# Moving a transpose and two copies within an attention loop's software pipeline

## The diff under test

The transposes of x1 go to bank 4 (bank 3 or 0 for the last tiles) and, but for one step, to a later place in TensorE's list: behind the first two masks and ahead of the keys and values of tile i+2. The queries' product, which writes bank 4, becomes a function of its own that waits for the copy of x1. On ScalarE the copy of x1 goes to the end of the step, and the denominators' copy behind the copy of the first chunk's probabilities. The transposes of queries and keys no longer wait for the copy of x1.

```diff
+        x1T_bank = lambda b: bank[4 if b < B - 4 else 3 if b < B - 1 else 0]
...
+            def queries(b):
+                if b >= 4:
+                    pe.wait_ge(act_x1_T, b - 3)
                 mm(latent_bank(b)[:, 0:QW], cqT[:, b % 2, :], wq_s[:], start=True, stop=True).then_inc(pe_queries, 1)
...
             def qk_transpose(b):
...
-                if b >= 3:
-                    pe.wait_ge(act_x1_T, b - 2)
...
             def out_project(b):
...
-                if 1 <= b < B - 1:
+                if b == B - 2:
                     pe.wait_ge(act_x1_T, b)
...
             def cross_transpose(b):
                 pe.wait_ge(dve_x1_normed, b + 1)
-                pe.wait_ge(act_keys_values, min(b + 4, B))
+                if b < B - 4:
+                    pe.wait_ge(dve_latents, b + 3)
+                if b == B - 4:
+                    pe.wait_ge(dve_x1, b + 2)
+                if b == B - 3:
+                    pe.wait_ge(act_x1_T, b)
                 for k in range(KD):
-                    last = tr(out_bank(b)[:, k * T:(k + 1) * T], xb[:, b % 2, k * 128:(k + 1) * 128], idf)
+                    last = tr(x1T_bank(b)[:, k * T:(k + 1) * T], xb[:, b % 2, k * 128:(k + 1) * 128], idf)
...
# TensorE's list, step i
-                if tiles(i - 2):
+                if i == B - 1:
                     cross_transpose(i - 2)
                 if tiles(i - 1):
                     weigh_values(n - 1)
...
                 if tiles(i + 1):
                     mask(i + 1, 0)
                     mask(i + 1, 1)
+                if tiles(i - 2) and i < B - 1:
+                    cross_transpose(i - 2)
                 if tiles(i + 2):
                     keys_values(i + 2)
+                    queries(i + 2)
...
# ScalarE's list, step i
                 exps(n)
                 if i == 0:
                     ctx_keys_out(1, 1)
-                if tiles(i - 2):
+                if i == B - 1:
                     x1T_out(i - 2)
-                if tiles(i - 1):
-                    rdT_out(i - 1)
-                if i == B - 1:
                     gates_out(1)
                 exps(n + 1)
                 prT_out(n)
+                if tiles(i - 1):
+                    rdT_out(i - 1)
                 exps(n + 2)
...
                 exps(n + 3)
                 prT_out(n + 2)
+                if tiles(i - 2) and i < B - 1:
+                    x1T_out(i - 2)
```

More of the change, by code:

```diff
@@ L647, in _ @@
             keys_values(0)
+            queries(0)
             latent_transpose(1)
@@ L652, in _ @@
             keys_values(1)
+            queries(1)
             pe.wait_ge(ld_table_b, 16)
@@ L1002, in x1T_out @@
                 copy(qx_s[:, b, XH:XH + KD, :].rearrange("p k t -> p (k t)"),
-                     bank[3 if b < B - 1 else 0][:, 0:D]).then_inc(act_x1_T, 1)
+                     x1T_bank(b)[:, 0:D]).then_inc(act_x1_T, 1)
             def gates_out(q):
```

## The computation

```python
# self-attention, 16 heads of 16, low-rank latents
cq  = layernorm(x @ W_dq, q_ln_w, q_ln_b)          # 128 wide
ckv = layernorm(x @ W_dkv, kv_ln_w, kv_ln_b)       # 170 wide
q = concat(cq @ W_uq,  rope(cq @ W_qr))            # 14 + 2 heads
k = concat((ckv @ W_ukv)[keys], rope(x @ W_kr));  v = (ckv @ W_ukv)[values]
x1 = x + softmax(causal(q @ k.T / 4)) @ v @ W_o.T
# cross-attention with 2 heads of 128: its queries are layernorm(x1)
x2 = x1 + cross(layernorm(x1), ctx)
out = x2 + experts(layernorm(x2))                  # top 2 of 16, and a shared expert
```

## Where the time went without the edit

| | |
|---|---|
| time, median of 3 runs | 308.15 us (304.18 to 308.17) |
| profiled execution: own time, span | 301.04 us, 299.2 us |
| busy share: PE, VectorE (DVE), ScalarE (ACT), GpSimd (POOL) | 85%, 54%, 40%, 31% |
| chain that ended last: PE, DVE, ACT, issue | 66%, 11%, 7%, 6% |
| a middle step (79.65 to 92.67 us) | 13.02 us; busy: PE 11.44, DVE 10.12, ACT 9.05, POOL 1.82 |
| transposes of probabilities, L541: idle just before them | 15.7 us, of which 13.6 behind ScalarE's copy L960 (1.58 us in the step at 79.65) |
| transposes of x1 (L583) in the step at 79.65 | 0.38 us |
| normalization of the latents, then rope on the keys (L1248 to L1220), same step | 85.35 to 86.54 us |

### One profiled run, no edit

The page is one execution under the profiler, slowest core; times in us unless marked ns, Lnnn a source line. Parts: engine busy times, 40 slices in busy tenths (PEclk is TensorE's granted clock), DMA queues, the critical chain, the costliest instruction groups (busy, mean ns, idle before and its releaser), DMA issues.

```text
span 299.2 us, 4947 instructions
## 1 busy us (share of the span) xinstructions
PE 253.0 (85%) x1528; PEld 171.8 (57%) x1528; DVE 161.6 (54%) x484; ACT 119.4 (40%) x444; POOL 92.7 (31%) x108
## 2 busy tenths in 40 slices
PE   2998787897979779798789998898988999999961
PEld 1564455555555546566568766575755565657650
DVE  2545556777787763223897489333342434244246
ACT  2246638668594775940324521121121221212210
POOL 3201010111111201010472005666756666764500
PEclk9999999999999999989999999999999999999996
DMA  7999876000000800000004000233223232322167
GB/s 225 271 306 372 259 166 148 7 2 2 2 0 2 275 0 2 1 2 0 0 0 137 7 0 3 56 89 100 91 70 90 90 96 83 102 77 66 70 196 242
DMA packets 20434, 27.74 MB, mean 93 GB/s; under 512 B 2672, under 2 KB 17402, under 8 KB 20410
## 3 DMA queue, kind: packets, MB, share of 16 engines
q1 hardware_dynamic: 15387, 17.77, 20.3%
q0 software_dynamic: 2976, 8.13, 9.1%
q10 hardware_dynamic: 2047, 1.54, 1.6%
HBM read 21.27 MB, written 6.16 MB: 92 GB/s over the span
## 4 chain that ended last, share of the span: by engine, by line
PE 66%; DVE 11%; ACT 7%; issue 6%; DMA 4%; POOL 2%; another core or an unknown queue 1%; SPq 0%; DVEq 0%; POOLq 0%; ACTq 0%
PE bank L859 13%; PE bank L852 6%; PE bank L541 5%; PE bank L502 4%; PE bank L475 4%; ACT pr_s L970 4%; PE bank L844 3%; PE bank L553 3%; PE bank L531 3%; PE bank L576 3%; PE bank L522 3%; PE bank L627 2%; DVE pr_s L1502 2%; DMA cv_s<-expert_out 2%; ACT prT L960 2%
## 5 line engine op out<-in xcount | busy, mean ns | idle before, releaser
L960 ACT ACTIVATE prT<-bank 128x512 f32<-128x512 f32 (+1 forms) x63 | 32.3, 513 | 80.3 <-PE bank L844 59.1
L970 ACT ACTIVATE pr_s<-bank,mx 128x128 f32<-128x128 f32 x128 | 46.2, 407 | 0.0
L852 PE MATMUL bank<-gu_s,bxT 128*128 x124 | 41.9, 460 | 0.0
L1508 DVE COPY by<-bank 128x256 f32<-128x256 f32 x31 | 13.2, 424 | 51.0 <-PE bank L859 42.1
L450 POOL DMA_INDIRECT expert_out<-by,prT x31 | 30.6, 988 | 24.3 <-issue 12.5
L445 POOL DMA_INDIRECT qx_s<-ffn_in,prT x31 | 30.3, 976 | 13.9 <-issue 8.8
L541 PE MATMUL bank<-tab,pr_s 128*128 128x128 f32 x128 | 20.5, 284 | 15.7 <-ACT prT L960 13.6
L859 PE MATMUL bank<-dn_s,prT 88*128 x124 | 32.2, 383 | 0.0
L970 ACT ACTIVATION_READ_ACCUMULATOR pr_s<-bank,mx 128x1 f32 x128 | 31.7, 247 | 0.0
L541 PEld LDWEIGHTS bank<-tab,pr_s 128*128 128x128 f32 x128 | 14.6, 143 | 22.1 <-ACT pr_s L970 16.5
L852 PEld LDWEIGHTS bank<-gu_s,bxT 128*128 128x128 f32 x124 | 21.2, 190 | 6.8 <-issue 0.2
(11 more groups left out here) (182 smaller groups left out, 451.0 us busy)
## 6 DMA issues: line engine op xcount, KB each, us to landing
gu_s<-in_w_gu SPq DMA_DIRECT2D x8, 704.0 KB, 9.1
dn_s<-in_w_dn SPq DMA_DIRECT2D x4, 704.0 KB
qx_s<-in_ctx_in SPq DMA_DIRECT2D x2, 512.0 KB, 10.0
ffn_in<-x_s SPq DMA_DIRECT2D x4, 256.0 KB, 2.5
cv_s<-expert_out SPq DMA_DIRECT2D x4, 256.0 KB, 3.9
gu_s<-expert_out SPq DMA_DIRECT2D x4, 256.0 KB, 5.5
out<-x_s ACTq DMA_DIRECT2D x8, 128.0 KB, 2.4
gu_s<-in_x_t SPq DMA_DIRECT2D x1, 768.0 KB, 12.5
```

Of the source, the lines that this page charges most:

```text
L852: last = mm(bank[2 + par][:, 0:2 * I], bxT[:, par, k, :], gu_s[:, k, bass.ds(e, 1), :], start=k == 0, stop=k == KD - 1)
L960: copy = lambda o, i: nc.scalar.activation(o, i, ACT.Copy)
L970: last = nc.scalar.activation(pr_s[:, n % 2, h, :], score_bank(n)[:, h * T:(h + 1) * T], ACT.Exp, bias=mx[:, n % 4, h:h + 1], accum_out=de ...
```

## On the chip

New time over old: 1.022, so slower.

Slower: 310.37 us against 304.28 us, medians of 10 runs each; ratio 1.022, 95% interval 1.0164 to 1.0277: slower beyond the noise, though not surely by 2%. The kernel before, at 308.15 us in its first three runs, came out lower in the later ones.

The account below looks back on a forecast made before the run. Bound by ScalarE's exps first, then TensorE to the next scores; the 1.0 us gain per middle tile goes to the latents' wait and moved transposes, so -1 to +1 us on 308.15: 307.5 us, range 303.5 to 309.5.

Parts of the forecast that it names:

- The gain: Middle tiles: two copies leave ScalarE's part, so TensorE's wait for the first probabilities' copy ends 1.0 us earlier.
- The denominators' copy: ScalarE: comes behind the first probabilities' copy, 85.26 instead of 84.14 us; VectorE's normalization goes from 84.61 to about 85.73.
- The latents: VectorE's latents with rope end about 87.25 us, not 86.54; TensorE waits until about 87.35, leaving 0.1 to 0.2 us gained.
- The step that failed: Middle tiles: the wait moves from one set of transposes to another, and they stay at about 13.0 us.
- The 0.3 us allowed for x1's transposes: Each tile with both copies: x1's two transposes now stand in the stretch that TensorE bounds, costing 0.3 us.
- The strongest surprise named: Normalizations catch up on idle VectorE, 0.8 us kept per tile, plus a low draw: 302 us; over 2% faster, chance 0.07.
- The level: Whole kernel: the sum was set on 308.15 us, with earlier runs 4 us apart and a low draw as likely after.

Follow-up runs that it names:

- second pair of profiles: The kernel before and the changed kernel, both unchanged, each profiled once more side by side: spans 302.8 and 310.4 us.
- two variants: Changed kernel with queries and keys copied out ahead of the normalization, ratio 1.0104; changed kernel with the denominators' copy ahead of the first probabilities' copy, ratio 1.0221.
- three other variants: Late denominators' copy alone in the kernel before, 1.0244; in the changed kernel, queries and keys copied out first, 1.0104, or denominators' copy one place earlier, 1.0221.

## Review

### Why the prediction was wrong

The forecast was no change, 307.5 us in a range of 303.5 to 309.5; the kernel took 310.37 us against 304.28 before, 2.2% longer.

- **The gain.** With two copies out of ScalarE's chain, TensorE's wait for the first probabilities was to end 1.0 us earlier in a step. It did: 5.80 us after the scores' start instead of 6.90.
- **The denominators' copy.** It was to move back by 1.1 us, and the attention's normalization on VectorE with it. It moved by 1.00 us, the normalization from 4.96 to 6.02 us.
- **The latents.** TensorE was to wait for them until almost the old point, leaving 0.1 to 0.2 us of the gain. They were transposed 0.23 us earlier than before. This step held as well.
- **The step that failed** is the next: that the wait merely moves to the latents and "middle tiles stay at about 13.0 us". It followed VectorE's list to the latents and stopped there. The next entry is the copying of the next tile's transposed queries and keys, and the output projection waits for it, because both use bank 3. That copying ended 8.53 us after the scores' start instead of 7.88, and the projection started 0.48 us later than before; this term was missing from the sum. The 0.3 us allowed for x1's transposes was right: 0.29 us came on top between the projection and the next scores, where they now stand. Together that is the 0.77 us by which a middle step grew, 13.02 to 13.79 us.
- **The other side of the range.** The strongest surprise named was a faster kernel; a longer step through VectorE's list was not among the rivals. The seventh step, which has no latents to wait for, also grew by 0.5 us through the same wait for the keys.
- **The level.** The forecast stood on 308.15 us, the median of three runs; ten runs gave 304.28.

The main cause of the slowdown is the late denominators' copy. Moved alone in the kernel before, it made the middle step 13.91 us and the kernel 2.4% slower (ratio 1.0244, 1.0096 to 1.0391). Put back alone in the changed kernel, with x1's transposes left in their new place, it brought the step to 13.14 us and the kernel to 0.7% above before (1.0073, 1.0018 to 1.0127). That the keys are the link was shown by copying the queries and keys out ahead of the attention's normalization on VectorE: the late denominators' copy stayed, TensorE's wait for the keys went, and the step was 13.14 us.

VectorE idled 1.38 to 1.40 us in every middle step ahead of the held-up normalization, while the queries and keys that it copies out two entries later were already transposed, or became so (in the step shown TensorE was done with them at 91.41 us, and VectorE began to copy them at 93.76). The Trainium skill says, in "TensorE: Matmul & The Clock Gate", section "Architectural detail: the array is 16× 32×32, not 1× 128×128", that ScalarE and VectorE take their queues strictly in order; the trace agrees: VectorE sat idle for another 0.91 us (to 92.32) with that copy ready behind the normalization.

Not all of the 2.2% is these waits. In a second pair of profiles, 7.6 us apart, the four middle steps and the seventh give 3.6 us at full clock. The second step gives 3.2 us, of which 0.6 to 0.9 is waiting by two variants that kept 2.4 GHz there (an estimate: 15.46 and 15.76 us against 14.84) and the rest goes with a stretch at 1.2 GHz. The part from the last scores on gives 2.0 us, 1.8 of them ahead of the choice of experts, at a mean clock of 0.93 against 0.97; the start took 1.3 us off. So in this pair some 4.2 to 4.5 us are waits, and about as much goes with the lower clock. Whether the change brings the lower clock in the second step is open: it was there in both traces of the changed kernel and in neither of the kernel before, but also in the trace with the denominators' copy put back, whose order in that step is the one before (17.6 us at a mean clock of 0.81), and in one of the three other variants.

### What to carry to other kernels

When a copy is moved back in one engine's list, follow what it releases through the whole list of the next engine, not only to the first entry that someone waits for: every later entry moves too, by the delay less the idle time that it uses up (here 1.06 us at the normalization and 0.65 at the keys), and the one with the least slack sets the price. The keys were ready 0.32 us ahead of the projection, of which 0.15 passes between their end and its start even when it waits for them; so 0.17 us of slack met a delay of 0.65, and 0.48 was lost. Two copies in one chain are two changes: moving the one whose result nobody needs soon (x1's transposes) cost 0.1 us a step; moving the one that VectorE waits for cost 0.9. And a span in one profile says little where runs lie 7 us apart: step lengths at full clock repeated within 0.03 us.

### What the runs showed of the hardware

TensorE's granted clock fell to 1.2 GHz within the second step of both traces of the changed kernel. In the second trace, the two longest idle times just before were 1.36 and 0.88 us:

```profile
45.05 0.66 PE L544 MATMUL bank<-tab,pr_s 128*128 128x128 f32 x4 [1.36 <-ACT pr_s L983]
...
47.02 1.05 PE L544 MATMUL bank<-tab,pr_s 128*128 128x128 f32 x4 [0.88 <-ACT prT L973]
...
49.92 2.04 PE L579 MATMUL bank<-wout_s,oT 128*128 128x256 f32 x4 [0.18 <-DVE kbd L1222]
```

The kernel before idles 1.36 and 1.16 us at the same places and kept 2.4 GHz in both its traces; the projection took 1.03 us there and 2.04 us here. The Trainium skill ("TensorE: Matmul & The Clock Gate", section "Part 1: The HAM clock gate") says that the gate's timing isn't tied to a kernel's start, so that one kernel shows a different number of slow matmuls from run to run. The runs show such a difference: the changed kernel's first step was at a mean clock of 0.90 in one trace (16.69 us) and at full clock in the other (15.12 us), with the same work in it.
